# Signalling the gram halves and the projections of a DLRM tower by a drain behind their last matmul

## The diff under test

The last matmul of each projection and of each gram half loses its increment. A drain instruction is put behind it in TensorE's queue, and the drain carries the same increment. There are 16 projections and 32 gram halves, so 48 drains. The matmuls, all waits, and the signals of all other stages are as before.

```diff
@@ def project(m):
                     mm = pe.matmul(PY[half][:, :, :].rearrange("p b c -> p (b c)"), wg[at, :],
                                    cs[at, m % 2, :, :].rearrange("p b c -> p (b c)"),
                                    start=False, stop=True, skip_group_check=True)
-                mm.then_inc(y_done, 1)
+                pe.drain(fusable=False).then_inc(y_done, 1)
@@ def gram_products(m, half):
                         mm = pe.matmul(PZ[2 * PR * h:2 * PR * h + 2 * PR, ITEMS * b:ITEMS * (b + 1)],
                                        of[:, 0:2 * PR], of, start=True, stop=True)
-                mm.then_inc(z_done, 1)
+                pe.drain(fusable=False).then_inc(z_done, 1)
```

## The computation

```python
x = layer_norm(dense_t @ Wd.T, gd, bd)                              # 512 x 128
y = layer_norm(jnp.einsum('bnd,ed->bne', sparse_t, Ws), gs, bs)     # 26 gathered rows of 64 a sample
y = jnp.einsum('bne,pn->bep', y, Wsi)                               # 26 -> 32
y = jnp.swapaxes(layer_norm(y, gsi, bsi), 1, 2)
T = jnp.concatenate([x[:, None, :], y], axis=1)                     # 512 x 33 x 128
Z = jnp.einsum('bnd,bmd->bnm', T, T)
out = layer_norm(Z[:, TRIL_I, TRIL_J] @ Wl.T, gl, bl)               # 528 -> 512, 384 kept
h = jnp.concatenate([out_kept, r_dense_t], axis=1)
h = jnp.maximum(h @ W_top1 + b_top1, 0.0)
h = jnp.maximum(h @ W_top2 + b_top2, 0.0)
y = h @ W_top3                                                      # 512 x 1
```

## Where the time went without the edit

| | us |
|---|---|
| median of 3 runs (lowest, highest) | 184.34 (183.68, 184.70) |
| profiled execution, its own time | 184.79 |
| span of the profile | 183.0 |
| PE busy, matmuls | 151.3 (83% of the span) |
| PEld busy, weight loads | 106.7 (58%) |
| DVE busy | 120.8 (66%) |
| ACT busy | 76.4 (42%) |
| POOL busy | 108.3 (59%) |
| the last chain: POOL, PE, issue | 41%, 35%, 13% of the span |

### Its profile

The page is one execution under the profiler, slowest core; times in us unless marked ns, Lnnn a source line. Parts: engine busy times, 40 slices in busy tenths (PEclk is TensorE's granted clock), DMA queues, the critical chain, the costliest instruction groups (busy, mean ns, idle before and its releaser), DMA issues.

```text
span 183.0 us, 3366 instructions
## 1 busy us (share of the span) xinstructions
PE 151.3 (83%) x1221; PEld 106.7 (58%) x1221; DVE 120.8 (66%) x326; ACT 76.4 (42%) x222; POOL 108.3 (59%) x139
## 2 busy tenths in 40 slices
PE   0283694789988495899979999999899999989894
PEld 0272543354745364465659678557777865785683
DVE  1491487282988948788887578979849796756300
ACT  3005122241554346243454574435637542852261
POOL 2777877777778787777777777777770004520000
PEclk9998559699999969699999999999999999999999
DMA  5489311111111013310111232111112100000000
GB/s 184 153 283 362 104 24 28 30 25 29 26 25 34 22 36 72 82 36 22 32 30 22 57 72 68 32 28 22 34 42 66 46 1 0 5 0 0 0 4 0
DMA packets 9730, 9.78 MB, mean 53 GB/s; under 512 B 3665, under 2 KB 7377, under 8 KB 9458
## 3 DMA queue, kind: packets, MB, share of 16 engines
q1 hardware_dynamic: 5954, 5.18, 9.0%
q0 software_dynamic: 3328, 3.41, 8.3%
q10 hardware_dynamic: 432, 0.97, 1.5%
HBM read 7.98 MB, written 0.00 MB: 44 GB/s over the span
## 4 chain that ended last, share of the span: by engine, by line
POOL 41%; PE 35%; issue 13%; DVE 5%; DMA 3%; ACT 2%; ACTq 0%
POOL emb L376 40%; PE pz L477 5%; PE pf L509 4%; PE pc L441 4%; PE pf L492 4%; PE py L462 3%; PE py L492 2%; PE pf L528 2%; DMA index_parts<-index_parts_dram 2%; PE tu L424 1%; DMA emb<-tables_dram,rows_at 1%; PE py L457 1%; DVE z L1011 1%; PE pf L496 1%; PE tu L520 1%
## 5 line engine op out<-in xcount | busy, mean ns | idle before, releaser
L376 POOL DMA_INDIRECT emb<-tables_dram,rows_at x104 | 100.3, 964 | 31.5 <-issue 31.2
L441 PE MATMUL pc<-wbd,emb 128*128 128x192 f32 (+4 forms) x128 | 29.7, 345 | 0.4 <-DVE emb L976 0.4
L441 PEld LDWEIGHTS pc<-wbd,emb 128*128 128x128 f32 x128 | 20.1, 203 | 15.8 <-issue 9.9
L982 DVE TENSOR_REDUCE y_ms<-ysq 128x16 f32<-128x512 f32 x32 | 20.4, 680 | 9.0 <-ACT ysq L712 9.0
L477 PE MATMUL pz<-T 128*64 128x67 f32 x512 | 22.6, 231 | 3.9 <-DVE T L991 3.3
L477 PEld LDWEIGHTS pz<-T 128*64 128x64 f32 x512 | 18.1, 139 | 12.3 <-issue 6.0
L991 DVE TENSOR_TENSOR T<-py,y_r 128x512 f32<-128x512 f32 x32 | 20.7, 688 | 0.6
L416 PE MATMUL tu<-proj_w,emb 128*128 128x128 f32 x52 | 13.0, 304 | 9.2 <-DMA emb<-tables_dram,rows_at 9.1
L424 PE MATMUL tu<-mbd,embT 128*128 128x128 f32 x104 | 17.9, 298 | 3.1 <-ACT embT L697 3.1
L712 ACT ACTIVATE ysq<-py 128x512 f32<-128x512 f32 x32 | 17.3, 592 | 7.4 <-PE py L462 7.4
L424 PEld LDWEIGHTS tu<-mbd,embT 128*128 128x128 f32 x104 | 15.8, 208 | 7.0 <-ACT embT L697 4.3
(11 more groups left out here) (140 smaller groups left out, 204.5 us busy)
## 6 DMA issues: line engine op xcount, KB each, us to landing
emb<-tables_dram,rows_at POOLq DMA_INDIRECT x104, 2.4
z<-gram SPq DMA_DIRECT2D x48, 32.0 KB
w<-w_dram SPq DMA_DIRECT2D x1, 1280.0 KB
wl<-wl_dram SPq DMA_DIRECT2D x1, 1024.0 KB
denseT<-denseT_dram ACTq DMA_DIRECT2D x1, 512.0 KB, 5.7
w<-w_dram SPq DMA_DIRECT2D x1, 512.0 KB
comb_w<-comb_w_dram ACTq DMA_DIRECT2D x1, 311.0 KB, 3.0
sel<-sel_dram SPq DMA_DIRECT2D x1, 240.0 KB, 5.8
```

The lines of the kernel that those rows point to most:

```text
L376: pool.indirect_dma_start(emb[:, 2 * pair + half, :], None, t["tables"], bass.IndirectOffsetOnAxis(ap=rows_at[:, 2 * g + half, j:j + 1], a ...
L441: mm = pe.matmul(PC[m % NPC][:, :, :].rearrange("p b c -> p (b c)")[:, col:col + n], of, wbd[:, :, :].rearrange("p b c -> p (b c)")[:, at: ...
L982: dve.tensor_reduce(y_ms[:, m % 2, half, :], ysq[:, half, :, :], AX_X, ALU.add).then_inc(y_ms_ready, 1)
```

## Measured

Slower: a run takes 3.5% more time than it did.

| | before | after |
|---|---|---|
| median, us (lowest, highest; 10 runs each) | 183.94 (183.53, 184.70) | 189.75 (189.52, 191.96) |
| ratio to before, 95% interval | | 1.0347 (1.0307 to 1.0387) |
| profiled execution, its own time / span, us | 184.79 / 183.0 | 191.22 / 189.4 |
| PE busy, us (share) | 151.3 (83%) | 151.9 (80%) |

The change costs 5.8 us by the medians. The ratio lies above that of the two medians (1.032), because the runs after fall into two bunches: six took 189.5 to 189.8 us, four 190.5 to 192.0 us. A further run of 192.46 us is counted as slow and left out. In a later set of rounds the same kernel took 189.18 us against 184.02 us, 5.2 us more, ratio 1.0273 (1.0253 to 1.0293). The matmuls themselves take as long as before; the time lies between them.

The account below looks back on a forecast made before the run. The prediction took GpSimd's gathers to set the pace until about 104 us, then TensorE to 162 us. 22 late drains at 0.13 us gave 2.9 us, added to 184.3 us: 187.2 us, between 184.6 and 190.6 us.

Parts of the forecast that it names:

- TensorE sets the pace from about 104 us on: From 104 to 162 us TensorE is idle only 1.4 us, so time added to its queue is added to the end.
- consumers gain nothing: Copy behind a gram half and square behind a projection get their signal no earlier; they began 0.04 and 0.05 us after modelled ends.
- 0.13 us a drain: Price of each drain at TensorE's seams: lost overlap plus retiring and starting anew, with bounds of 0.05 and 0.25 us.
- 0.07 us for the lost overlap: At the seam, the next weight load starts 0.07 us before the modelled end; the drain takes that overlap.
- the second half: At each seam, an estimate of as much again as the 0.07 us overlap, for retiring the drain and starting anew.
- The count of 22 late drains: Between 104 and 162 us the chain that ended last has 15 gram halves and 7 projections, 22 drains: 2.9 us.
- the 26 earlier drains: Drains before 104 us, absorbed by the waits for gathers, or nearly.
- The case for no change: Row and column groups change at every seam, so the drain retires in the empty array's shadow: 184.3 us; within 0.5%, chance 0.18.

## Looking back

### Why the prediction was right in direction and in the main place, and too small

**The cause.** A drain is done only when the matmuls before it are. Behind a stage's last matmul it stops TensorE's queue from working ahead of the array. From about 104 us on TensorE sets the pace. Each of the 23 drains there made the seam behind it, the stretch to the next stage's first matmul, 0.15 to 0.16 us longer, or 0.30 to 0.31 us where a standalone wait instruction runs behind the drain (two cost 0.02 us); 4.8 us in sum, of which 0.8 us was given back. With these late drains alone the kernel took 188.78 against 184.88 us. With bare drains and the signals back on the matmuls it was as slow as with signalling drains (190.63 us, ratio 1.0337, against 1.0347), so the signal's carrier is no part of it. From 104 us on the clock is no part of it either: TensorE's granted clock from there to 162 us is 1.00 with and without drains.

**Right: TensorE sets the pace from about 104 us on.** I read that from its idle time, 1.4 us in 58. The late drains make up most of the loss: 3.9 us, against 1.7 us by the early ones alone. It holds but for one place, where 0.43 us of the lag was given back at a wait for a gather.

**Right: consumers gain nothing.** ScalarE's copy began 0.06 us after the modelled end of the gram products, before 0.04 us, and its square 0.05 us after that of the projection, as before.

**Wrong: 0.13 us a drain.** This is the mis-sized term. The mean over the 23 late drains is 4.8 / 23 = 0.21 us. My 0.07 us for the lost overlap and as much again for retiring the drain and starting anew give 0.14 us, nearly the 0.15 us measured at the cheap seams: 0.02 to 0.03 us until the drain is done, 0.06 us to the next start, 0.07 us of overlap. That the second half, a guess, came out so near is luck. What I left out is that waits which the queue had handled during the matmuls come after the drain instead. Eleven seams had the cheap price, ten the dear one. An added, already met wait behind each drain (191.29 us) turned ten cheap seams into dear ones by its trace; the same wait without a drain left the time at 184.61 us (ratio 0.999). The count of 22 late drains, read from the chain that ended last, was one short: the trace has 16 gram halves and 7 projections there. The chain itself names only 14 of the halves, not 15, as between 125.4 and 130.5 us it runs through ScalarE and VectorE.

The Trainium skill says on its page "PSUM — Partial Sum Buffer", section "Engine vs sequencer instructions", that a drain waits until the engine is fully idle, and that the increment belongs on the producing matmul, a drain being for a standalone barrier. The trace agrees: the drain's record ends 0.02 to 0.03 us after the last matmul's modelled end at nearly all seams. On its page "Perfetto Trace Analysis", section "Per-engine timelines", the Trainium skill has the sequencer fetch and decode the next instruction only after it has executed such an instruction and pushed its update. The trace agrees: the standalone wait, 0.05 us long, begins 0.10 to 0.11 us after the drain's end, and the next matmul 0.21 us after it.

**Wrong: the 26 earlier drains cost next to nothing.** There are 25 of them, and alone they cost 1.7 us (185.74 against 184.02 us). The waits for gathers swallow the lag up to about 65 us; after 70 us too few are left, and with early drains the chain leaves the gathers already at 74 us, not at 104 us. That the chain ran through the gathers up to 104 us said only who released the work there, not how much room TensorE had: it was idle 1.7 us between 80 and 104 us. In the trace with the early drains alone, those from 80 us on add 1.9 us, and 1.4 us of it is given back.

**The sum.** Forecast were 2.9 us, all late; measured are 3.9 late and 1.7 early in separate kernels, and 5.8 us together (5.2 us in a later set of rounds), all by the medians. The time of 189.75 us lies within the range of 184.6 to 190.6 us, near its upper end; the forecast change was half of the measured one. The case for no change, that the drain retires in the shadow of an array that runs empty anyway, holds at none of the 23 late seams but the two where TensorE waits for another engine.

### What to carry to other kernels

Leave the increment on the last matmul: where TensorE sets the pace, a drain there cost 0.15 us at each seam here, and twice that if a standalone wait stood behind it. To price an instruction that stops the queue, look not only at the overlap that it ends, but at what the queue has been doing in the meantime: count the standalone waits behind it. Met waits by themselves were free here as long as matmuls streamed (184.61 us with 48 more of them).

### What the runs showed of the hardware

A met wait that became its own instruction cost TensorE 0.15 us behind a drain. Behind streaming matmuls it cost nothing after 100 us; at one seam there where TensorE stood waiting for VectorE, the kernel with waits and no drains lost 0.11 us. A second standalone wait behind the same drain cost 0.10 us. Added waits became instructions of their own only in part, 22 of 48 here. A drain carrying an increment and a bare drain cost nearly the same: 0.15 and 0.18 us at the projections, 0.31 and 0.30 us where a standalone wait follows. A few drains are held up for longer, in one case until 0.52 us after the last matmul's modelled end; why is not shown.
